# One-hots made and fetched for 16 edge tiles at a time instead of 8, in the stage that builds a graph's adjacency

## The edit

A group is 16 steps instead of 8. VectorE's instructions have twice the length and are half as many; GpSimd fetches 8 rows for a group instead of 4; its buffer is two groups deep instead of four, so that it holds 16 rows as before, while the buffers of the made one-hots double. The number of steps stays 992, and each turn of TensorE's loop has 32 steps as before.

```diff
-GRP = 8
-STEPS = -(-(N_EDGES // P + NWIN) // (4 * GRP)) * 4 * GRP
+GRP = 16
+STEPS = -(-(N_EDGES // P + NWIN) // (2 * GRP)) * 2 * GRP
 SG = -(-STEPS // P)
...
     AHEAD = 4
     MADE = GRP // 2
     FETCHED = GRP - MADE
-    TURN = 4
+    TURN = 2
```

## The program it belongs to

```python
edge_index = jnp.stack([src, dst])
x = _layernorm(x + _L0_gnn_ref(x, src, dst, edge_weight), axis=-1)   # 3 x segment_sum(w * emb[src], dst)
x = _layernorm(x + _L1_gnn_ref(x, ..., edge_index), axis=-1)         # attention over the edges, 4 heads
x = _layernorm(x + _L2_gnn_ref(x, edge_index, ...), axis=-1)         # segment_sum(x[src], dst), two matmuls
x = _layernorm(x + _L3_gnn_ref(x, src, dst, ...), axis=-1)           # 3 layers with max, min, sums over the edges
```

## The kernel as it stood

| | before |
|---|---|
| median of 3 runs | 6308.8 us (6307.63 to 6309.9) |
| the profiled execution | 6311.06 us, span 6309.3 us |
| mean granted TensorE clock | 0.871 |
| busy: PE, DVE, ACT, POOL | 4358.8, 3813.8, 1978.5, 3122.9 us |
| `blocks_fetched` by GpSimd, L313 | 496 DMAs, 642.4 us |
| `ps_windows` by TensorE, L331 and L333 | 332.4, 333.8 and 332.7 us |

### Profiler output for the unedited kernel

The page is one execution under the profiler, slowest core; times in us unless marked ns, Lnnn a source line. Parts: engine busy times, 40 slices in busy tenths (PEclk is TensorE's granted clock), DMA queues, the critical chain, the costliest instruction groups (busy, mean ns, idle before and its releaser), DMA issues. The chain is left out here.

```text
span 6309.3 us, 71860 instructions
## 1 busy us (share of the span) xinstructions
PE 4358.8 (69%) x18076; PEld 2507.0 (40%) x18077; DVE 3813.8 (60%) x4637; ACT 1978.5 (31%) x3489; POOL 3122.9 (49%) x3576
## 2 busy tenths in 40 slices
PE   5888768984007777766677776677777766776775
PEld 3444435552002222334444444444444434444443
DVE  7988752014999999423555554555555555555556
ACT  0122220002228888322333332333323223332332
POOL 5777751000000000005777776377777637777772
PEclk9999999995559999887889888888888888888887
DMA  2446568762321111346877776478787727787772
GB/s 57 130 147 183 179 195 268 276 233 83 116 91 61 51 61 51 137 155 201 249 240 245 245 247 185 123 244 250 244 248 241 221 86 244 246 249 245 243 249 60
DMA packets 716217, 1148.19 MB, mean 182 GB/s; under 512 B 74881, under 2 KB 570730, under 8 KB 696544
## 3 DMA queue, kind: packets, MB, share of 16 engines
q1 hardware_dynamic: 611536, 927.02, 43.8%
q0 software_dynamic: 104592, 220.10, 13.7%
HBM read 749.33 MB, written 397.49 MB: 182 GB/s over the span
## 5 line engine op out<-in xcount | busy, mean ns | idle before, releaser
L1406 POOL DMA_INDIRECT gathered<-P,gather_idx x2352 | 2237.3, 951 | 627.6 <-issue 575.7
L1531 DVE TENSOR_TENSOR_SCAN running<-pen_rows,running,ps 128x512 f32<-128x512 bf16 x1170 | 1434.0, 1267 | 3.1 <-issue 0.3
L1578 ACT COPY run_rows<-ps 128x512 f32<-128x512 f32 x1176 | 631.1, 588 | 2125.8 <-PE ps L1418 2122.5
L1448 PE MATMUL ps<-span_counts,powers 128*128 128x448 f32 x2100 | 1047.3, 628 | 39.1 <-DMA span_counts<-C 14.8
L1455 PE MATMUL ps<-ident,gathered 128*128 128x128 f32 x2352 | 424.6, 309 | 837.1 <-DMA gathered<-P,gather_idx 834.6
L1477 DVE COPY gather_idx<-src_cols 128x4 int32 (+1 forms) x600 | 114.7, 193 | 1337.3 <-PE ps L1455 1311.5
L1054 PE MATMUL ps<-gat_share,gat_message 128*32 128x400 f32 x1600 | 557.5, 502 | 524.1 <-ACT gat_message L997 524.1
L1455 PEld LDWEIGHTS ps<-ident,gathered 128*128 128x128 f32 x2352 | 300.8, 157 | 1214.2 <-DMA gathered<-P,gather_idx 1017.4
L1418 PE MATMUL ps<-ident,running 128*128 128x128 f32 x4704 | 739.1, 309 | 26.9 <-DVE running L1531 25.4
L313 POOL DMA_INDIRECT blocks_fetched<-unit_rows,step_block_index x496 | 642.4, 1295 | 216.3 <-issue 129.8
L1418 PEld LDWEIGHTS ps<-ident,running 128*128 128x128 f32 x4704 | 637.8, 161 | 43.8 <-issue 31.7
(11 more groups left out here) (301 smaller groups left out, 4758.6 us busy)
## 6 DMA issues: line engine op xcount, KB each, us to landing
extremes<-run_rows SPq DMA_DIRECT2D x588, 512.0 KB
pen_rows<-pens SPq DMA_DIRECT2D x294, 512.0 KB
ring<-A_blocks SPq DMA_DIRECT2D x75, 1600.0 KB, 8.0
span_counts<-C SPq DMA_DIRECT2D x525, 224.0 KB, 4.5
ring<-C SPq DMA_DIRECT2D x50, 1600.0 KB, 6.8
C<-stage_c SPq DMA_DIRECT2D x25, 1600.0 KB
A_blocks<-stage_a SPq DMA_DIRECT2D x25, 1600.0 KB
ring<-C SPq DMA_DIRECT2D x25, 1562.5 KB, 7.2
```

The costliest lines, as they stand in the source:

```text
L1406: pool.indirect_dma_start(out=got[:, u, q, :], out_offset=None, in_=st["P"], in_offset=bass.IndirectOffsetOnAxis(ap=idx[:, u, q:q + 1], ax ...
L1448: last = pe.matmul(ps[:, SUM + i, 0:SPAN], powers[:, u % 2, i, :], counts[:, u, :], start=start, stop=isinstance(turn, int) and turn == TU ...
L1531: last = dve.tensor_tensor_scan(run[:, u % 2, i, :], pen[:, half, i, u % 2 * EI:(u % 2 + 1) * EI], ps[:, IN + u % 2, :], start, ALU.add, op)
L1578: act.copy(rows[:, u, :, i, :], ps[:, BACK + 2 * (u % 2) + i, :].rearrange("p (q f) -> p q f", f=FEAT)).then_inc(s_rows.sem, 1)
```

## Timing with the edit

Slower: a run takes 2.2% more time than it did.

The changed kernel takes 6442.6 us (median of 4; 6440.45 to 6450.27) against 6308.2 us before: ratio 1.0216, 95% interval 1.0202 to 1.0229, so 134 us slower. The whole of it lies in the stage that was changed: the first instruction behind it (`big_col`) started at 925.69 us before and starts at 1059.56 us now, 133.9 us later.

What follows compares the result with a forecast made beforehand. It took TensorE as the stage's limit before, with GpSimd's held fetches setting the pace after. About 68 us for held fetches plus 8 for less room and later start gave +76 us: 6384 us, range 6325 to 6425.

Steps and rivals of the forecast that it cites:

- a fetch gets through only at a gap: In the adjacency stage, a GpSimd fetch waits for the next gap between VectorE's instructions; alone it takes 0.94 us.
- four or five fetches would get through during a making: In a making of 10.8 us four or five of eight fetches get through, as 1.13 us instructions miss every second gap.
- at most 14 us of TensorE's waits for VectorE: Fewer fixed costs save 26 us of VectorE's time; TensorE waits for no more than about 14, not won.
- a later start: The first making in the adjacency stage takes 11 us instead of 5.7, adding 5 us.
- 45 groups x 1.5 us, fading to nothing: Held fetches lose 2.2 us a group at first, nothing after some 45 of 62 groups: about 68 us.
- The pace of a group of 16 steps: GpSimd's fetches need about 14.8 us per 16 steps, against TensorE's 12.6 early and 15.5 late.
- 3 to 4 cycles of 1.24 us: Fetches left over after a making of 10.8 us need 3 to 4 cycles of idle VectorE.
- the slower of the two engines sets the pace: GpSimd at 14.8 us per 16 steps sets the pace; its loss fades as TensorE slows to 15.5.
- Less room ahead of the fetches: Less room ahead of GpSimd's fetches and the later start together add about 8 us.

## Afterwards

### Why the prediction was right in its direction and cause, and too low in its size

**The cause of the outcome.** The change made the kernel 134 us slower (6308.2 to 6442.6 us), all of it in the building stage, because GpSimd's indirect DMAs wait for a gap between VectorE's instructions, and the change made the instructions twice as long and the gaps half as many. A fetch of rows took 1.30 us before and 1.61 us after, 155 us more over 496 fetches, on an engine that had almost no slack early in the stage (from 160 to 260 us it was busy for 80 of 100 us, and each of its 67 fetches had 0.30 us of issue before it). TensorE, which had not waited for fetched rows at all, waited 143 us for them. With the same groups of 16 and the same two-deep buffers but each long instruction cut into two, the kernel took 6301.3 us: the whole loss gone. With only the longest cut, 6371.1 us. With the one-hots left out behind the first two groups a fetch took 0.97 us and the kernel 6276.5 us.

**Direction and mechanism: right.** The prediction read from one fetch of the kernel before (started at 503.61, ended 0.90 us after a VectorE instruction gave way at 504.74) that a fetch gets through only at a gap. Of the fetches that last over 1.0 us, 343 before and 243 after, all but one each end 0.90 us after such a gap. It forecast that four or five fetches would get through during a making, the seven VectorE instructions that write the one-hots of a group: four did, in 60 of 62 makings. The Trainium skill, SBUF — State Buffer, section "SBUF: two separate sides", says that GpSimd and VectorE share a pair of ports which the first taker holds for its whole instruction; for VectorE it names two-port modes, and two SBUF inputs against a GpSimd operation that reads SBUF. It also says that a DMA issued by GpSimd waits for its descriptors to be written while VectorE runs in such a mode. The trace agrees as far as it goes: all seven instructions of a making have two SBUF inputs, and the longest fetch grew with them from 2.04 to 4.24 us. No run varied the number of inputs, so the shared ports as the reason are not shown here; the wait for the gap is.

**What the change saves: it exists and is small, but only a part is what was named.** The prediction allowed at most 14 us of TensorE's waits for VectorE, less 5 for a later start, and said that it would not be won while GpSimd sets the pace. With the fetches behind the first ring of slots left out of both kernels the change is worth 15 us (6299.8 against 6285.0 us). The waits for VectorE behind the first fell from 13.1 to 3.3 us and the first grew from 13.5 to 18.5, 4.8 us less in all; 9.3 us more are idle time that the profile puts down to "issue", and the prediction had no term for it. In the changed kernel none of it shows: TensorE waited 27.4 us for VectorE, 27.3 before.

**The size: wrong, 76 us forecast against 134.** The failing step was the sum "45 groups x 1.5 us, fading to nothing": the loss per group was put too low, it did not fade, and two smaller terms were missed.

- The pace of a group of 16 steps was put at 14.8 us, a loss of 2.2 us against the 12.6 before. Early in the stage a group took 15.7 us (102 steps in 100 us), a loss of 3.1. The fetches alone took 8 x (1.61 + 0.30) = 15.3 us. The prediction's own terms, 10.8 us of making and 3 to 4 cycles of 1.24 us for the fetches left over, give 14.5 to 15.8 us, and it took a value near the lower end; with four fetches a making, as it nearly always was, they give 15.8. The first 494 of the 992 steps took 400 us before and some 97 us more after. The prediction had at most 31 x 2.2 = 68 us there, and 8 us for the later start and less room. (A loss that falls evenly from 2.2 us to nothing over 45 groups is 50 us and not 68; the 1.5 was itself on the high side of the 2.2, and hid a part of the error.)
- The loss did not fade. It was assumed that the slower of the two engines sets the pace, so that TensorE at 15.5 us a group late in the stage would hide GpSimd at 14.8. The second half of the steps lost another 36 us, where the prediction, nearly faded out, had at most 21 of its 68 (14 of 45 groups). Both engines waited there: TensorE 49 us for rows, and GpSimd 22 us for TensorE. So neither hid the other.
- Less room ahead of the fetches was put at about 3 us (8 less the 5 of the later start, which was right). With each slot released by itself instead of by whole groups the kernel took 6417.1 us, 25 us less, two thirds of it in the second half.
- The slower TensorE was left out, as told below.

A part of the late loss can be read from the trace, but was not tried by itself. Each finished tile is stored in two DMAs of 1.6 MB, and rows that come just in time seem to land later beside it. Two waits of the changed kernel, an early one without a store and a late one with it:

```profile
110.66 1.97 POOL L313 DMA_INDIRECT blocks_fetched<-unit_rows,step_block_index  x1 [0.30 <-issue]
...
114.68 0.51 PE L331 MATMUL ps_windows<-cells,rows 128*128 128x400 bf16 x1 [6.56 <-DMA blocks_fetched<-unit_rows,step_block_index]
...
673.53 4.23 POOL L313 DMA_INDIRECT blocks_fetched<-unit_rows,step_block_index  x1 [0.30 <-issue]
...
676.56 0.37 SPq L397 DMA_DIRECT2D C<-stage_c  x1
677.13 3.67 SPq L398 DMA_DIRECT2D A_blocks<-stage_a  x1
...
683.85 0.51 PE L331 MATMUL ps_windows<-cells,rows 128*128 128x400 bf16 x1 [5.90 <-DMA blocks_fetched<-unit_rows,step_block_index]
```

The group's last fetch ended at 112.63 and TensorE went on 2.05 us later; beside the store it ended at 677.76 and TensorE went on 6.09 us later. From 500 us on ten of TensorE's waits for rows follow such a store, and it goes on 3.6 to 6.6 us after the last fetch instead of 2.1; the excess adds up to 32 us. The two late waits without a store ended 2.1 and 2.4 us after the fetch, and the one early wait behind a store (241.05) 5.3 us after it. Before the change the same stores held nobody: a group's last fetch ended at least 3.5 us, and mostly some 17 us, before TensorE came to its rows. How much of the 32 us would remain without the stores is open.

TensorE also ran slower after the long waits. From 503.90 to 508.00 us, behind a wait of 6.64 us, the granted clock was 0.61, between its levels of 1.2 and 2.4 GHz, and until 507.6 us matmuls took 0.51 to 0.54 us instead of 0.33; before the wait, from 490.00 to 497.20 us, the clock was 1.00. In the stage its busy time grew by 36 us (717.4 to 753.8). That follows from the waits and is no cause beside them, since it was gone with the instructions cut in two (716.4 us). How much of the 36 us lengthened the kernel, and how much lay where TensorE would have waited for rows anyway, is open.

### What to carry to other kernels

Before merging VectorE instructions, look at what GpSimd does beside them: if it issues DMAs, the length of the longest VectorE instruction and the number of gaps are a resource, and here an instruction saved was worth an estimated 0.06 us (from the starts of the kernel before), and a held fetch cost up to 3.3 us. The fetch's cycle (here 1.24 us) should not lie just above the spacing of the gaps. If bigger groups are wanted for the hand-over, keep the instructions short inside them: groups of 16 with short instructions cost nothing here. And where two engines run at nearly the same pace with little room between them, do not count on the slower one to hide the other: here both waited. A deeper buffer was not tried.

### What the runs showed of the hardware

- In this stage a GpSimd indirect DMA gets in between two VectorE instructions that follow each other without a wait, and then ends 0.90 us after the later one's start. It is held for one instruction, not for the whole run of seven: the longest hold was 3.3 us (4.24 less 0.94) beside instructions of 3.48 us, and 1.1 us beside those of 1.82.
- The phase matters beside the sum. With the short instructions at 0.60 to 0.65 us from start to start the fetches took every second gap, 1.25 us on, and eight fitted into 11.5 us; with seven instructions at 1.14 us and more it was four in 10.9 us.
- Behind a wait of 6.64 us TensorE's granted clock was 0.61 for the next 4.1 us, with matmuls of 0.51 to 0.54 us, where it had been 1.00 and 0.33 us.
